# Four gather buffers and two dense chunks moved into the edge loop of a graph network on one core

## The chip, the cores and the metric

The kernel runs on one core of a Trainium2 chip. The metric is the device time of one execution in microseconds. Engines are named as the profile names them: PE is TensorE, DVE VectorE, ACT ScalarE, POOL GpSimd, SP SyncE.

## What is computed

100000 nodes with 64 features each (`x`), 25000 edges from node `src` to node `dst`, sorted by `dst` in the input. Two graph layers follow one another, each added to its input and normalised over the 64 features. Cut to what matters:

```python
# layer 0: edge weights from the similarity of the two transformed nodes
Wh  = h @ W + b
sim = dot(Wh[row], Wh[col]) / max(|Wh[row]| * |Wh[col]|, EPS)      # one number for an edge
base = adj_v * softplus(d0 * deg_v + d1) * (row != col)
prop_pos = segment_sum((base * relu(sim))[:, None] * Wh[col], row)   # prop_neg alike
out0 = scale * (c0 * prop_pos + c1 * prop_neg + c2 * Wh)
x1   = layernorm(x + out0)
# layer 1: an edge network, its sum for a node, and a node network
m   = silu(silu([x1[row], x1[col], edge_attr] @ We1.T + be1) @ We2.T + be2)
agg = segment_sum(m, row)
out = layernorm(x1 + silu([x1, agg] @ Wn1.T + bn1) @ Wn2.T + bn2)
# row = src, col = dst
```

## The kernel before

The work has two kinds. **Dense chunks**: the 100000 nodes are taken in 98 chunks of 1024 rows, as if no node had an edge; each chunk is loaded on SP, goes through a pipeline five steps deep over PE, ACT and DVE, and is stored to the output. **Edges**: the 25000 edges are sorted by `src` on the chip, padded to 196 tiles of 128, and handled in 49 groups of four tiles. Nodes that have edges are computed again with their sums and scattered over the dense result.

The program has these stages, and each engine runs its own instruction stream through them, tied to the others by semaphores.

1. *Start.* POOL gathers the rows `x[dst]` for all 196 tiles (indirect DMAs, L476, into a ring of 9 pieces), while DVE sorts the edges. ACT writes edge attributes into the same pieces, and SP stores each piece of 14 tiles to `edge_rows` in DRAM (`store_rows`). The last 8 stores stand between the first dense loads, by the table `LOADS_FIRST` (L403).
2. *Early stretch.* `early_steps()` runs `EARLY` = 24 steps of the dense pipeline on PE, ACT and DVE before any edge work.
3. *First edge loop*, `body_a`, unrolled for 49 groups and 5 more. For a group, POOL gathers four tiles of `x[src]` (`src_at`) and four of `edge_rows` (`edge_at`) into one buffer `xg` (L479 to L491), 1 us of POOL for each tile. PE transposes the buffer (L606), ACT copies the transposed rows (L824) and takes the edge data out of it (L826, L827, which signals `a_edge`). With that the buffer is free. `Wh`, the similarity, a running sum along the sorted edges (L1271) and its transpose follow, spread over this body and the next two. DVE writes the sums of a group to `sm` in the body two groups later (L1284, `a_sum`), and POOL scatters them to `prop_sums`, four indirect DMAs for a group, six groups behind its gathers (L495 to L499). Between these stand the remaining dense steps: `STEPS` (L91) deals `CHUNKS - EARLY + LAG` = 79 steps to the 49 groups as evenly as whole numbers allow, one or two for each.
4. *Second edge loop*, `body_b`, for 49 groups backwards: POOL gathers the sums of the destination nodes (`dst_at`) into the buffers `pg` and scatters finished rows to the output (L505 to L516), one group's four scatters seven groups behind its gathers.

What sets the order around the change: POOL's stream is fixed. At group 0 it issues the 12 `src_at` gathers of groups 0 to 2, waits for the piece stores, then gathers `edge_at` of group 0, of group 1 and of group 2. From group 3 on it waits before each group until PE and ACT are through with the group three back (`wait(pool, a_xt_ps, i - 2)`, `wait(pool, a_edge, i - 2)`), since the group reuses that buffer. The `pg` buffers are the three `xg` and, as a fourth, a half of `zd[0]` of the dense pipeline. For this reason POOL waits for all of `x1d_set` (L504) ahead of the second loop.

`rows8` holds bias rows as three bf16 parts on the partitions 0, 32 and 64, each repeated 8 times. It is built by DVE ahead of the early stretch (L1069 to L1081). Its fourth kind, `ROW_C`, is used by no matmul.

## Time and profile before

| | us |
|---|---|
| median of 3 runs | 1517.75 |
| the runs | 1517.45 to 1519.02 |
| the profiled execution | 1518.03 |
| its span in the trace | 1516.1 |

The span is the time from the first to the last instruction that the profiler saw on the core; the execution's own time is 1.9 us more. In the page, "busy" is the time in which an engine executes, and the idle time before an instruction is put down to what released it; "issue" is idle time for which the profile shows no wait. For an indirect DMA on POOL the busy time is that of writing its descriptors, and the data lands later. In the timeline each row is: start, duration, engine, line, operation, what it writes and reads, how many were merged, and in brackets the idle time before it with its releaser.

### The profile page before, as it was taken

The numbers are of one execution on the slowest core, as the hardware profiler recorded it, in microseconds if no ns is written. First come the engines' busy times: TensorE is split into PE (matmuls) and PEld (weight loads), VectorE is DVE, ScalarE is ACT, GpSimd is POOL, SyncE is SP. The second block draws the span as 40 slices with busy tenths as digits, with TensorE's granted clock in tenths as the row PEclk, the third lists the DMA queues.
The fourth block names the chain that finished last, engine by engine and source line by source line (L and its number), as shares of the span: only waits on it lengthen the run. The fifth ranks groups of instructions, "written<-read, shape, count | busy, mean of one in ns | idle before, by whom it ended". The sixth has DMA issues, their size and how long they took to land. (4 is left out here: it accounts for less than half of the span.)

```text
span 1516.1 us, 30329 instructions
## 1 busy us (share of the span) xinstructions
PE 1043.3 (69%) x6217; PEld 787.2 (52%) x6217; DVE 1098.6 (72%) x3674; ACT 724.9 (48%) x1527; POOL 1140.4 (75%) x1187
## 2 busy tenths in 40 slices
PE   0114666788888887887787878637777777877773
PEld 0103545666676666666666766524444444544541
DVE  7676666787878887887777787737777777666662
ACT  4002454565565666655564555314445554344441
POOL 7777777667777777777777777777777777777776
PEclk9999999999999999999999899759999999888786
DMA  8984444333333333333333333221111111111110
GB/s 177 386 330 157 140 147 154 102 102 100 104 99 101 106 104 100 100 105 90 102 103 89 96 99 86 73 53 40 39 39 38 38 41 38 35 38 39 34 27 21
DMA packets 130383, 146.69 MB, mean 97 GB/s; under 512 B 77396, under 2 KB 80097, under 8 KB 130118
## 3 DMA queue, kind: packets, MB, share of 16 engines
q1 hardware_dynamic: 78128, 77.98, 16.7%
q0 software_dynamic: 37632, 41.31, 12.5%
q10 hardware_dynamic: 14486, 25.90, 4.6%
q8 instruction: 47, 0.77, 0.2%
q14 instruction: 90, 0.74, 0.2%
HBM read 65.11 MB, written 80.48 MB: 96 GB/s over the span
## 5 line engine op out<-in xcount | busy, mean ns | idle before, releaser
L464 POOL DMA_INDIRECT out_dram<-sm,out_at x196 | 195.7, 999 | 59.7 <-issue 58.8
L456 POOL DMA_INDIRECT xg<-in_x_dram,src_at x196 | 187.6, 957 | 67.0 <-issue 57.6
L460 POOL DMA_INDIRECT prop_sums<-sm,sum_at x196 | 191.7, 978 | 59.7 <-issue 58.5
L456 POOL DMA_INDIRECT y_all<-in_x_dram,dst_i x196 | 189.5, 967 | 60.9 <-issue 59.4
L456 POOL DMA_INDIRECT xg<-edge_rows,edge_at x196 | 185.1, 944 | 59.7 <-issue 58.5
L581 PE MATMUL p_t<-x1t,wt 128*128 128x512 f32 x196 | 108.4, 635 | 101.3 <-ACT x1t L782 101.3
L456 POOL DMA_INDIRECT xg<-prop_sums,dst_at x148 | 142.8, 965 | 46.7 <-issue 46.1
L672 PE MATMUL p_w<-xt,wt 128*128 128x512 f32 x98 | 73.0, 836 | 86.7 <-ACT xt L911 86.7
L773 ACT ACTIVATE sqd<-p_e 128x512 f32<-128x512 f32 x98 | 58.6, 598 | 145.1 <-PE p_e L547 109.5
L547 PEld LDWEIGHTS p_o<-n_w,hd 128*128 128x128 f32 x784 | 111.0, 205 | 4.5
L547 PEld LDWEIGHTS p_e<-z_w,xdt 128*128 128x128 f32 x784 | 110.1, 203 | 4.2
L547 PE MATMUL p_o<-n_w,hd 128*128 128x128 f32 x784 | 111.0, 288 | 0.0
L547 PE MATMUL p_e<-z_w,xdt 128*128 128x128 f32 x784 | 110.0, 286 | 0.0
L789 ACT ACTIVATE hd<-p_t,bn_col 128x512 f32<-128x512 f32 x98 | 67.3, 687 | 80.2 <-PE p_t L581 80.0
L1271 DVE TENSOR_TENSOR_SCAN run<-links,run,p_x 64x512 f32<-64x512 f32 x48 | 61.0, 1272 | 58.8 <-ACT links L855 58.8
L893 ACT ACTIVATE sq<-wh 128x512 f32<-128x512 f32 x49 | 30.9, 630 | 130.4 <-DVE wh L1347 130.4
L581 PEld LDWEIGHTS p_t<-x1t,wt 128*128 128x128 f32 x196 | 29.4, 190 | 122.0 <-issue 122.0
L885 ACT ACTIVATE x1d<-p_w,be_col 128x512 f32<-128x512 f32 x49 | 33.7, 687 | 115.9 <-PE p_w L674 115.9
L674 PEld LDWEIGHTS p_w<-vd,wt 128*128 128x128 f32 x392 | 70.1, 252 | 35.3 <-issue 35.3
L1163 DVE TENSOR_TENSOR vd<-p_o,x1d 128x512 f32<-128x512 f32 x98 | 67.8, 692 | 16.6 <-PE p_o L547 16.0
L1175 DVE TENSOR_REDUCE raw<-sqv 128x8 f32<-128x512 f32 x98 | 66.6, 679 | 16.4 <-ACT sqv L796 16.4
L1150 DVE TENSOR_TENSOR x1d<-zd,p_z 128x512 f32<-128x512 f32 x98 | 67.4, 688 | 14.5 <-DVE p_z L1134 11.5
(240 smaller groups left out, 2983.1 us busy)
## 6 DMA issues: line engine op xcount, KB each, us to landing
prop_sums<-y_all SPq DMA_DIRECT2D x49, 512.0 KB, 6.4
xd<-in_x_dram SPq DMA_DIRECT2D x98, 256.0 KB
out_dram<-od ACTq DMA_DIRECT2D x98, 256.0 KB
edge_rows<-y_all SPq DMA_DIRECT2D x14, 686.0 KB, 4.3
prop_sorted<-sm SPq DMA_DIRECT2D x49, 128.0 KB
xd<-prop_sorted SPq DMA_DIRECT2D x25, 128.0 KB, 2.2
y_all<-in_x_dram,dst_i POOLq DMA_INDIRECT x196, 3.5
xg<-in_x_dram,src_at POOLq DMA_INDIRECT x196
```

Of the source, the lines that this page charges most:

```text
L456: nc.gpsimd.indirect_dma_start(to, None, table, bass.IndirectOffsetOnAxis(ap=index, axis=0))\
L460: nc.gpsimd.indirect_dma_start(table, bass.IndirectOffsetOnAxis(ap=index, axis=0), of, None)\
L464: nc.gpsimd.indirect_dma_start(table, bass.IndirectOffsetOnAxis(ap=index, axis=0), of, None, bounds_check=N - 1, oob_is_err=False).then_in ...
L547: last_mm = mm(p[:, s], left[:, s], right, start=False, stop=k == 3)
L581: mm(p_t[:, :], wt[:, 7, :], x1t[:, :], start=True, stop=True).then_inc(hd_ps, 1)
L672: mm(p_w[:, :], wt[:, 0, :], xt[q][:, :], start=True, stop=False)
L674: last_mm = mm(p_w[:, j * P:(j + 1) * P], wt[:, 1 + j, :], eft, start=False, stop=j == G - 1)
L789: A(hd[:, :], p_t[:, :], ACT.Silu, bias=bn1_col[:, :]).then_inc(hd_set, 1)
L1150: TT(r8(x1d[(EARLY + c) % 2]), r8(zd[(EARLY + c) % 2]), bc(roots_at[:, V1], F), ALU.mult).then_inc(x1d_set, 1)
L1163: TT(vd[(EARLY + c) % 2][:, :], p_o[:, :], x1d[(EARLY + c) % 2][:, :], ALU.add).then_inc(vd_set, 1)
L1175: V.tensor_reduce(raw[:, V2], r8(sqv), AXX, ALU.add).then_inc(var2_set, 1)
L1271: TTS(run[1 - q][:, :], links[:, :], p_x[0:F, :], 0.0 if isinstance(i, int) and i == 1 else run[q][:, G * P - 1:G * P], ALU.mult, ALU.add)\
```

## The change

`EARLY` becomes 22, so the early stretch runs 22 steps and `STEPS` deals 81 steps to the 49 groups: 32 groups have two, 17 have one (30 and 19 before). The last two entries of `LOADS_FIRST` each move one load forward. There are four buffers `xg`, all waits and indices on them go by four, and the fourth takes the place of `zd[0]` among the `pg`; the wait on `x1d_set` goes. `ROW_C` is dropped from `rows8`, `part_b`, `part` and `left`.

```diff
-    EARLY = 24
+    EARLY = 22
...
-        ROW_Z, ROW_N2, ROW_WH, ROW_C = range(4)
+        ROW_Z, ROW_N2, ROW_WH = range(3)
         ones_b = sb("ones_b", [65, P], BF16)
-        rows8 = sb("rows8", [65, 4, R, F], BF16)
+        rows8 = sb("rows8", [65, 3, R, F], BF16)
...
-        xg = [sb(f"xg{q}", [P, G, ROW + F]) for q in range(3)]
+        xg = [sb(f"xg{q}", [P, G, ROW + F]) for q in range(4)]
...
-        pg = [a[:, :, 0:F] for a in xg] + [zd[0][:, 0:G * F].rearrange("p (g f) -> p g f", g=G)]
+        pg = [a[:, :, 0:F] for a in xg]
...
-            LOADS_FIRST = (3, 6, 8, 11, 14, 16, 19, 21)
+            LOADS_FIRST = (3, 6, 8, 11, 14, 16, 18, 20)
...
-                q = i % 3
+                q = i % 4
                 if i < GROUPS:
-                    wait(pool, a_xt_ps, i - 2)
-                    wait(pool, a_edge, i - 2)
-                    for n in range(i, i + 3 if i == 0 else i if i < 3 else i + 1):
+                    wait(pool, a_xt_ps, i - 3)
+                    wait(pool, a_edge, i - 3)
+                    for n in range(i, i + 4 if i == 0 else i if i < 4 else i + 1):
                         for j, t in enumerate(tiles(n)):
-                            gather(xg[n % 3][:, j, ROW:ROW + F], x, src_at[:, t:t + 1], a_xg[n % 3])
+                            gather(xg[n % 4][:, j, ROW:ROW + F], x, src_at[:, t:t + 1], a_xg[n % 4])
...
-            pool.wait_ge(x1d_set, CHUNKS)
...
-                    wait(pe, a_xg[i % 3], (i // 3 + 1) * (32 * G))
+                    wait(pe, a_xg[r], (k + 1) * (32 * G))
...
-            for kind, of in ((ROW_Z, zrow), (ROW_N2, bn2_c), (ROW_WH, brow), (ROW_C, brow_c)):
+            for kind, of in ((ROW_Z, zrow), (ROW_N2, bn2_c), (ROW_WH, brow)):
                 t = ch.mark(V.tensor_copy(left[:, kind, :], of[:, :]))
...
-                                         left[p0:p0 + 1, :, :].unsqueeze(2).to_broadcast([1, 4, R, F]))
+                                         left[p0:p0 + 1, :, :].unsqueeze(2).to_broadcast([1, 3, R, F]))
```

On POOL, at the start of the first edge loop, the rows read before (one row is four DMAs, one for a tile):

```order
L456 DMA xg0<-in_x_dram,src_at 128x64 x4
L456 DMA xg1<-in_x_dram,src_at 128x64 x4
L456 DMA xg2<-in_x_dram,src_at 128x64 x4
L456 DMA xg0<-edge_rows,edge_at 128x98 x4
L456 DMA xg1<-edge_rows,edge_at 128x98 x4
L456 DMA xg2<-edge_rows,edge_at 128x98 x4
L456 DMA xg0<-in_x_dram,src_at 128x64 x4
```

and now:

```order
L456 DMA xg0<-in_x_dram,src_at 128x64 x4
L456 DMA xg1<-in_x_dram,src_at 128x64 x4
L456 DMA xg2<-in_x_dram,src_at 128x64 x4
L456 DMA xg3<-in_x_dram,src_at 128x64 x4
L456 DMA xg0<-edge_rows,edge_at 128x98 x4
L456 DMA xg1<-edge_rows,edge_at 128x98 x4
L456 DMA xg2<-edge_rows,edge_at 128x98 x4
L456 DMA xg3<-edge_rows,edge_at 128x98 x4
L456 DMA xg0<-in_x_dram,src_at 128x64 x4
```

Eight more DMAs stand ahead of the first reuse of `xg0`, and four more ahead of the last `edge_at` gather of group 0.

On PE, the end of the body of group 7 before; `p_x<-ident,msgl` is the transpose that ends the edge work of a body, and the next body begins with L606:

```order
L540 MATMUL p_o<-rows,ones_b 128x512
L547 MATMUL p_o<-n_w,hd 128x128 x4
L645 MATMUL p_s<-centre,run 128x64 x4
L653 MATMUL p_x<-ident,msgl 128x128 x4
L606 MATMUL p_t<-ident,xg 128x128 x4
```

and now, where the lines are one less:

```order
L539 MATMUL p_o<-rows,ones_b 128x512
L546 MATMUL p_o<-n_w,hd 128x128 x4
L539 MATMUL p_e<-rows,ones_b 128x512
L546 MATMUL p_e<-z_w,xdt 128x128 x4
L572 MATMUL p_x<-ident,x1d 128x128 x4
L555 MATMUL p_d<-ident,xd 128x128 x4
L580 MATMUL p_t<-x1t,wt 128x512
L644 MATMUL p_s<-centre,run 128x64 x4
L652 MATMUL p_x<-ident,msgl 128x128 x4
L539 MATMUL p_o<-rows,ones_b 128x512
L546 MATMUL p_o<-n_w,hd 128x128 x4
L605 MATMUL p_t<-ident,xg 128x128 x4
```

A second dense step stands in the body of group 7, the first group whose number of steps differs.

## Rows read from the trace of the kernel before

**Rows 1.** The page: busy time of each engine, share of the span, instructions.
```profile
PE 1043.3 (69%) x6217; PEld 787.2 (52%) x6217; DVE 1098.6 (72%) x3674; ACT 724.9 (48%) x1527; POOL 1140.4 (75%) x1187
```
**Rows 2.** The page's groups: busy and mean ns | idle before and its releaser.
```profile
L456 POOL DMA_INDIRECT xg<-in_x_dram,src_at x196 | 187.6, 957 | 67.0 <-issue 57.6
L460 POOL DMA_INDIRECT prop_sums<-sm,sum_at x196 | 191.7, 978 | 59.7 <-issue 58.5
```
**Rows 3.** Timeline of POOL, 253 to 352 us: start, duration, [idle before].
```profile
253.63 0.94 POOL L456 DMA_INDIRECT xg<-in_x_dram,src_at  x1 [0.30 <-issue]
...
282.35 0.94 POOL L456 DMA_INDIRECT xg<-edge_rows,edge_at  x1 [0.30 <-issue]
286.53 0.94 POOL L456 DMA_INDIRECT xg<-in_x_dram,src_at  x1 [3.24 <-ACT dst_at L827]
...
309.20 0.94 POOL L456 DMA_INDIRECT xg<-in_x_dram,src_at  x1 [3.00 <-ACT dst_at L827]
...
334.95 0.98 POOL L456 DMA_INDIRECT xg<-in_x_dram,src_at  x1 [0.94 <-ACT dst_at L827]
...
351.12 0.99 POOL L456 DMA_INDIRECT xg<-in_x_dram,src_at  x1 [1.28 <-ACT dst_at L827]
```
**Rows 4.** Timeline of POOL, the first gather of the second loop.
```profile
1006.05 0.98 POOL L456 DMA_INDIRECT xg<-prop_sums,dst_at  x1 [1.96 <-issue]
```
**Rows 5.** Timeline of PE: first dense transposes, a late early step, group 0.
```profile
131.38 1.09 PE L556 MATMUL p_d<-ident,xd 128*128 128x128 f32 x4 [19.46 <-DVE n_w L1089]
...
268.66 1.05 PE L547 MATMUL p_o<-n_w,hd 128*128 128x128 f32 x8
...
284.08 0.60 PE L606 MATMUL p_t<-ident,xg 128*128 128x128 f32 x4
```
**Rows 6.** Timeline of ACT: the copy that marks bodies 0, 3, 5, 6, 28, 48.
```profile
284.87 0.59 ACT L824 COPY xt<-p_t 128x512 f32<-128x512 f32 x1 [2.15 <-PE p_t L606]
...
317.46 0.58 ACT L824 COPY xt<-p_t 128x512 f32<-128x512 f32 x1
...
349.41 0.59 ACT L824 COPY xt<-p_t 128x512 f32<-128x512 f32 x1
...
359.80 0.58 ACT L824 COPY xt<-p_t 128x512 f32<-128x512 f32 x1
...
671.26 0.59 ACT L824 COPY xt<-p_t 128x512 f32<-128x512 f32 x1
...
971.49 0.58 ACT L824 COPY xt<-p_t 128x512 f32<-128x512 f32 x1 [0.43 <-PE p_t L606]
```
**Rows 7.** Timelines of POOL and PE: group 48, last gather and first transposes.
```profile
967.42 0.94 POOL L456 DMA_INDIRECT xg<-edge_rows,edge_at  x1 [0.30 <-issue]
...
970.74 0.60 PE L606 MATMUL p_t<-ident,xg 128*128 128x128 f32 x4
```
**Rows 8.** Timelines of DVE and POOL: sums of groups 2 and 47, scatter 47.
```profile
350.98 0.41 DVE L1284 TENSOR_TENSOR sm<-p_s,last 128x256 f32<-128x256 f32 x1
...
992.99 0.39 DVE L1284 TENSOR_TENSOR sm<-p_s,last 128x256 f32<-128x256 f32 x1
...
994.21 0.97 POOL L460 DMA_INDIRECT prop_sums<-sm,sum_at  x1 [0.30 <-issue]
```
**Rows 9.** Timelines of POOL and DVE, 123 to 130 us.
```profile
123.34 1.75 POOL L456 DMA_INDIRECT y_all<-in_x_dram,dst_i  x1 [0.30 <-issue]
125.40 1.94 POOL L456 DMA_INDIRECT y_all<-in_x_dram,dst_i  x1 [0.30 <-issue]
127.64 1.79 POOL L456 DMA_INDIRECT y_all<-in_x_dram,dst_i  x1 [0.30 <-issue]
129.73 0.94 POOL L456 DMA_INDIRECT y_all<-in_x_dram,dst_i  x1 [0.30 <-issue]
...
125.30 1.22 DVE L1073 CAST rows<-left 1x2048 bf16<-1x2048 f32 x1
```
**Rows 10.** The last dense scalings (L1150) in the window 940 to 1005 us.
```profile
L1150 DVE TENSOR_TENSOR x1d<-zd,p_z x3: 687/689/689, 940.1 to 958.9; 128x512 f32<-128x512 f32 x3
```
**Rows 11.** Timelines of DVE and POOL: group 0's result and its scatter.
```profile
1043.89 0.42 DVE L1339 TENSOR_TENSOR sm<-p_o,ry 128x256 f32<-128x256 f32 x1
...
1046.31 1.02 POOL L464 DMA_INDIRECT out_dram<-sm,out_at  x1 [0.31 <-issue]
```

More of the change, by code:

```diff
@@ L149, in gnn @@
         PARTS = (0, 32, 64)
-        ROW_Z, ROW_N2, ROW_WH, ROW_C = range(4)
+        ROW_Z, ROW_N2, ROW_WH = range(3)
         ones_b = sb("ones_b", [65, P], BF16)
-        rows8 = sb("rows8", [65, 4, R, F], BF16)
-        part_b = sb("part_b", [P, 4, F], BF16)
-        part = sb("part", [P, 4, F])
-        left = sb("left", [P, 4, F])
+        rows8 = sb("rows8", [65, 3, R, F], BF16)
+        part_b = sb("part_b", [P, 3, F], BF16)
+        part = sb("part", [P, 3, F])
+        left = sb("left", [P, 3, F])
         rmean = sb("rmean", [P, 3])
@@ L270, in gnn @@
         od_set = sem("od_set"); od_out = sem("od_out")
-        a_edge = sem("a_edge"); a_xg = [sem(f"a_xg{k}") for k in range(3)]
+        a_edge = sem("a_edge"); a_xg = [sem(f"a_xg{k}") for k in range(4)]
         a_xt_ps = sem("a_xt_ps"); a_xt = sem("a_xt"); a_wh_ps = sem("a_wh_ps"); a_wh = sem("a_wh")
@@ L605, in body_a @@
                     for j in range(G):
-                        last_mm = tr(p_t[:, j * P:(j + 1) * P], xg[i % 3][:, j, META:META + 2 * F], ident[:, :])
+                        last_mm = tr(p_t[:, j * P:(j + 1) * P], xg[r][:, j, META:META + 2 * F], ident[:, :])
                     last_mm.then_inc(a_xt_ps, 1)
@@ L824, in body_a @@
                     nc.scalar.copy(xt[0][:, :], p_t[:, :]).then_inc(a_xt, 1)
-                    wait(act, a_xg[i % 3], (i // 3 + 1) * (32 * G))
-                    nc.scalar.copy(edge[:, grp(i), :], xg[i % 3][:, :, 0:EF + 1])
-                    nc.scalar.copy(dst_at[:, grp(i)], xg[i % 3][:, :, EF + 1].bitcast(I32)).then_inc(a_edge, 1)
+                    wait(act, a_xg[r], (k + 1) * (32 * G))
+                    nc.scalar.copy(edge[:, grp(i), :], xg[r][:, :, 0:EF + 1])
+                    nc.scalar.copy(dst_at[:, grp(i)], xg[r][:, :, EF + 1].bitcast(I32)).then_inc(a_edge, 1)
                 dense_sq(k, steps[0])
```

## The prediction

> **What bounds the kernel now.** I read the busy shares first: POOL is busy 1140.4 us of a span of 1516.1 [rows 1]. That looks like 75% but is nearly everything, because all its work is 1176 indirect DMAs (six sets of 196) and the groups show about 0.3 us of "issue" idle before each [rows 2]. In the timeline of POOL, 23 issues lie between 253.63 and 282.35 with no gap in them [rows 3], 1.249 us each; 1176 x 1.249 is 1469 us of the 1516. POOL is the bound from the first microseconds to the last, and the other engines matter only where POOL waits for them. So the second view is that same timeline searched for idle stretches above the usual 0.30. There are five of any size after the start: 3.24, 3.00, 0.94 and 1.28 us in the first 70 us of the edge loop [rows 3], and 1.96 us where the second loop begins [rows 4]. The first four name ACT's copy of dst_at on L827 as what ended them, and that is the copy that signals a_edge. It says that a buffer xg is free.
>
> Third, why is ACT late there? PE's transposes of group 0 (L606) start at 284.08, directly behind the early stretch of dense chunks [rows 5], while POOL had filled all three buffers by 283.3 (282.35 plus 0.94) [rows 3]. I follow the body of each group by its copy on L824 [rows 6]. A body with one dense step takes 10.39 us (349.41 to 359.80). From body 3 (317.46) to body 28 (671.26) there are 25 bodies, 16 with two steps and 9 with one: (353.80 - 9 x 10.39) / 16 = 16.27 us for two steps. POOL needs 12 issues, 15.2 us, for a group. The bodies are faster on average, so POOL's waits die out, and later it is the bodies that wait for landings.
>
> **The change part by part.**
>
> *The fourth buffer.* POOL issues 16 gathers by src_at and then 16 by edge_at before it first needs a free buffer: 253.63 + 32 x 1.249 = 293.6 instead of 283.6. Later it waits for the body four groups back, not three. The other side of this: the last gather of group 0 is now the 20th instead of the 16th, so it is issued at 253.63 + 19 x 1.249 = 277.4. For the last group PE started 970.74 - 967.42 = 3.3 us after the issue of such a gather, as soon as its previous work let it [rows 7]. Body 0 can therefore start on PE at 280.7, and on ACT 0.8 later, at 281.5 (before 284.87).
>
> *22 early chunks.* The last early step in after is the step whose p_o matmuls stand at 268.66 before [rows 5] and end about 1 us later. So two chunks fewer would free PE some 14 us sooner, at 269.7, but body 0 can only use 284.08 - 280.7 = 3.4 us of that. For 11 us PE has nothing to do. Thus of this edit 3.4 us of earlier bodies is left, and the two chunks now cost 2 x (16.27 - 10.39) = 11.8 us inside the edge loop.
>
> *What POOL then meets.* With bodies 3.4 us earlier and the same durations (the first extra step lies in group 7), a_edge of group 0 comes about 282.4, wanted at 293.6. By the same counting the next waits for a buffer have 8 us or more. The closest point becomes a scatter. POOL reaches that of group 2 behind 72 gathers (groups 0 to 8) and 8 scatters of 1.28 us each [rows 2]: 253.63 + 72 x 1.249 + 8 x 1.28 = 353.8. Its sums were written at 351.39 before [rows 8] and would be at 348.0: 5.8 us of slack. After that each group adds slack, until the extra steps eat some. All four waits go: 2.94 + 2.70 + 0.64 + 0.98 = **7.26 us** over the 0.30 between issues.
>
> *Does the gain survive the end of the loop?* Before, body 48 began at 971.49, held by its landing [rows 6]. Running free it would have begun at 284.9 + 32.6 (bodies 0 to 2) + 28 x 16.27 + 17 x 10.39 = 949.7, so 22 us in hand. After, 30 bodies of two steps and 15 of one lie between: 281.5 + 32.6 + 644.0 = 958.1, while the landing comes 7.9 us (with the next term) earlier, at 963.6. **5.5 us** stay in hand. POOL's scatter of group 47 began at 994.21 with its sums written at 993.38 [rows 8]: 0.83 us more. So the chain of bodies may lose 6.3 us over 48 groups before POOL stands at the end. The tail behind the last landing has the same work and shifts as a whole.
>
> *Dropping ROW_C.* The rows that build rows8 shrink to three quarters: one memset, three casts on L1073 and small copies. That takes 3 x 0.3 us of casts and some more off VectorE's way to the early stretch, hidden behind the 11 us that PE will be idle. But something else shows. POOL issues take 0.94 us; three take 1.75, 1.94 and 1.79, and these are the three that overlap the casts, of which one stands in the rows [rows 9]. That is 2.66 us of POOL, and POOL is the bound. Casts of three quarters should return a quarter of it, 0.66 us; bounds are 0 (the delay is fixed per collision) and 0.9 (the delay ends with the cast: 3 x 0.3). I take **0.66**, near the middle.
>
> The Trainium skill (SBUF — State Buffer, section SBUF: two separate sides) says that descriptors for POOL's DMAs are not written while VectorE holds the shared port pair in a fast two-port mode, and that the loser waits out the whole instruction. By that the term would be the upper bound, and the time 0.2 us lower; the trace agrees in kind, with the three long issues.
>
> *pg without zd[0], and the wait on x1d_set gone.* The last dense scaling (L1150) starts at 958.9 [rows 10], 47 us before POOL gets there at 1004. The 1.96 us belongs to the scatters' landings (a_acc), which stays. Worth nothing. The second loop issues the same 392 DMAs; its first scatter at 1046.31 had its data at 1044.31 [rows 11], so 2.0 us of slack hanging on POOL's own first gather, which shifts along.
>
> *Loads and stores on SP.* Each of the last two piece stores now stands one chunk load sooner, so a load may queue behind a wait for a piece that is landing. The last such gather is issued just ahead of 253.63, so SP is free again by about 257, and any delay of an early step falls into the 11 us of PE idle. Without that cover it would cost at most the 3.3 us of a landing. POOL asks for the last store only behind its 16th gather, at 273.6. Nothing.
>
> **The sum.** 7.26 + 0.66 = 7.92. Against the profiled execution: span 1516.1 - 7.9 = 1508.2, time 1518.0 - 7.9 = 1510.1. Its time was 0.28 above the median of the runs, 1517.75, so **1509.8 us** by the median.
>
> **The rivals.**
>
> 1. *The bodies don't catch up and POOL stands at the end.* Two-step bodies vary with TensorE's clock, and 6.3 us in hand over 48 bodies is 0.13 us each. For it: before, the margin was 22 us and nobody could see this. Against: the number already is an average with the dips in it. Losing 8 to 10 us would give stalls of 2 to 4: 1512 to 1514.
>
> 2. *The idle PE starts the loop slow.* After 19.46 us of idle, four transposes took 1.09 us; four such take 0.60 in the running loop [rows 5], about half the rate, and dense work went on at the slow rate for some steps. Here 11 us of idle stand ahead of body 0. If one body's PE work doubles, bodies come some 5 us later: the slack of 5.8 and the 5.5 at the end just cover it, 1509.8 still or a little more. If two do (10 us), POOL waits 4 us at the scatters of the first groups or at the end, not both: 1514. The Trainium skill (TensorE: Matmul & The Clock Gate, section What's actually happening) has it that an idle array is held at 1.2 GHz and activity releases it to 2.4; it speaks against this change, as only the kernel after has such an idle stretch there.
>
> 3. *The edge loop becomes bound by the bodies: slower.* One mechanism: the 11.8 us of added dense work come on top of bodies that run longer because PE never rests. Each body of a group from 3 on must be 0.14 us longer to reach POOL at all, 0.32 to eat the gain (6.3 + 7.9 = 14.2 us over 45), and 0.38 to be slower by 0.2%: 1521 and above. For it: two-step bodies are longer than POOL's 15.2 us already. Against: the mean in after is (32 x 16.27 + 17 x 10.39) / 49 = 14.2.
>
> 4. *It doesn't do what it says.* If the four waits came from the queue of DMAs and not from the buffers, they stay and only the casts' part is left: 1517.1. Against: all four waits name ACT's copy, and the wait for a buffer is what the code has at just these points.
>
> **How the numbers follow.** Chances: forecast 0.68 (1508.4 to 1511.5), rival 1 0.16, rival 2 with a stall 0.08, rival 3 0.04, rival 4 0.04. What a measurement here can tell from no change is about 0.2%, 3 us, so faster means below 1514.7: the forecast, rival 1 and most of rival 2, 0.89; the same 0.07; slower 0.04. The range: low end 1508.4 by the whole 0.9 for the casts and half a microsecond of scatter between runs (the three runs of before spread 1.6, mostly upward); high end 1514.0, taking in rival 1 and most of 2. About 0.1 is left above.
>
> **What would show it.** In POOL's timeline of the changed kernel: no idle above 0.4 us between 254 and the end of the edge loop (right), or one at a scatter near 353 (rival 2), or one at the scatters of groups 46 to 48 (rival 1). PE idle for about 11 us ahead of the first L605, which starts at 280.7. Three long issues of 1.5 to 1.7 us near 123. The bodies of groups 30 to 40 still running behind their landings. The second loop's first gather at 998.1. The forecast is wrong if a wait of POOL of 2 us or more stands anywhere in the edge loop.

## The result, and the profile after

| | before | after |
|---|---|---|
| median of 3 runs, us | 1517.75 | 1508.83 |
| the runs | 1517.45 to 1519.02 | 1508.15 to 1508.91 |
| the profiled execution | 1518.03 | 1508.15 |
| its span | 1516.1 | 1506.2 |

The ratio of the times is 0.9938, with a 95% interval of 0.9915 to 0.9960: the changed kernel is faster by 0.4 to 0.9%. By that ratio it takes 0.9938 x 1517.75 = 1508.3 us, 1.5 us less than forecast and just below the low end of the range; the median of its own three runs is 1.0 us below the forecast.

Since POOL is the bound from end to end, its timeline can be cut at a few of its instructions and each piece compared. The four pieces add up to the span:

| stretch of POOL's timeline | before | after | gained | forecast |
|---|---|---|---|---|
| start of the span to POOL's first issue | 4.43 | 4.32 | 0.11 | 0 |
| to the first gather by src_at | 249.20 | 247.43 | 1.77 | 0.66 |
| first edge loop, to the second loop's first gather | 752.42 | 745.08 | 7.34 | 7.26 |
| second loop, to the end of the span | 510.05 | 509.37 | 0.68 | 0 |
| sum | 1516.10 | 1506.20 | 9.90 | 7.92 |

The edge loop did what was forecast. The surplus stands in the second row, where the casts are, and in the last one, which the repetitions below show to be scatter.

The page after, answering [rows 1] and [rows 2] (busy us and share; then busy us, mean ns | idle before and its releaser):

```profile
PE 1039.1 (69%) x6217; PEld 780.2 (52%) x6217; DVE 1100.0 (73%) x3673; ACT 726.3 (48%) x1527; POOL 1137.9 (76%) x1187
...
L460 POOL DMA_INDIRECT prop_sums<-sm,sum_at x196 | 191.7, 978 | 59.7 <-issue 57.9
...
L456 POOL DMA_INDIRECT xg<-in_x_dram,src_at x196 | 187.6, 957 | 59.7 <-issue 59.1
```

The idle time ahead of the src_at gathers was 67.0 us for 196 and is 59.7, the same as ahead of the scatters: what is left is 0.3 us for each issue. The difference of 7.3 us is the forecast term of 7.26. POOL's own timeline (start, duration, idle before) at the places of [rows 3], [rows 8] and [rows 4]:

```profile
251.75 0.94 POOL L456 DMA_INDIRECT xg<-in_x_dram,src_at  x1 [0.30 <-issue]
...
275.46 0.94 POOL L456 DMA_INDIRECT xg<-edge_rows,edge_at  x1 [0.30 <-issue]
...
291.70 0.94 POOL L456 DMA_INDIRECT xg<-in_x_dram,src_at  x1 [0.31 <-issue]
...
352.02 1.00 POOL L460 DMA_INDIRECT prop_sums<-sm,sum_at  x1 [0.30 <-issue]
...
985.01 0.97 POOL L460 DMA_INDIRECT prop_sums<-sm,sum_at  x1 [0.30 <-issue]
...
996.83 0.98 POOL L456 DMA_INDIRECT xg<-prop_sums,dst_at  x1 [1.94 <-issue]
```

The gather at 291.70 is the first that needs a buffer back, and it doesn't wait. No idle stretch above 0.32 us is left in the edge loop, and the 1.94 us ahead of the second loop stayed, as forecast. The two scatters are the closest points; VectorE had written their sums at 347.27 and 983.18:

```profile
346.86 0.41 DVE L1283 TENSOR_TENSOR sm<-p_s,last 128x256 f32<-128x256 f32 x1
...
982.79 0.39 DVE L1283 TENSOR_TENSOR sm<-p_s,last 128x256 f32<-128x256 f32 x1
```

That is 4.75 us of slack at the scatter of group 2 (forecast 5.8) and 1.83 us at the scatter of group 47.

TensorE and ScalarE around group 0, and the copies that mark bodies 0, 1, 3, 38 and 48 (compare [rows 5] and [rows 6]):

```profile
270.98 1.05 PE L546 MATMUL p_o<-n_w,hd 128*128 128x128 f32 x8
...
278.18 1.08 PE L605 MATMUL p_t<-ident,xg 128*128 128x128 f32 x4 [6.14 <-DMA xg<-edge_rows,edge_at]
...
279.45 0.59 ACT L823 COPY xt<-p_t 128x512 f32<-128x512 f32 x1 [8.94 <-PE p_t L605]
...
288.45 0.58 ACT L823 COPY xt<-p_t 128x512 f32<-128x512 f32 x1 [0.87 <-PE p_t L605]
...
313.14 0.58 ACT L823 COPY xt<-p_t 128x512 f32<-128x512 f32 x1
...
810.11 0.58 ACT L823 COPY xt<-p_t 128x512 f32<-128x512 f32 x1 [0.69 <-PE p_t L605]
...
961.91 0.59 ACT L823 COPY xt<-p_t 128x512 f32<-128x512 f32 x1 [1.29 <-PE p_t L605]
```

PE now waits for a landing ahead of body 0, and starts 2.7 us behind the issue at 275.46. From 810.11 on the bodies are spaced by POOL's 15.2 us, so in this execution they have caught up with the landings at group 38, and body 48 is held by its landing, as before. (In the repetition e11 they catch up only at group 47.)

### The profile page after: what moved, and what is told of

Same layout as the page of the kernel before. It is cut to its first block and busy times, and to the rows that moved or that the text cites. A ratio compares the mean times of both kernels' runs of the same rounds, so it can differ in the third digit from the quotient of the medians.

```text
span 1506.2 us, 30329 instructions
## 1 busy us (share of the span) xinstructions
PE 1039.1 (69%) x6217; PEld 780.2 (52%) x6217; DVE 1100.0 (73%) x3673; ACT 726.3 (48%) x1527; POOL 1137.9 (76%) x1187
## 5 line engine op out<-in xcount | busy, mean ns | idle before, releaser
L460 POOL DMA_INDIRECT prop_sums<-sm,sum_at x196 | 191.7, 978 | 59.7 <-issue 57.9
L456 POOL DMA_INDIRECT xg<-prop_sums,dst_at x196 | 188.9, 964 | 61.4 <-issue 61.0
L456 POOL DMA_INDIRECT xg<-in_x_dram,src_at x196 | 187.6, 957 | 59.7 <-issue 59.1
L456 POOL DMA_INDIRECT xg<-edge_rows,edge_at x196 | 185.0, 944 | 59.7 <-issue 59.4
L671 PE MATMUL p_w<-xt,wt 128*128 128x512 f32 x98 | 57.0, 665 | 86.8 <-ACT xt L910 86.8
L673 PEld LDWEIGHTS p_w<-vd,wt 128*128 128x128 f32 x392 | 66.2, 241 | 25.6 <-issue 25.6
```

The costliest lines, as they stand in the source:

```text
L456: nc.gpsimd.indirect_dma_start(to, None, table, bass.IndirectOffsetOnAxis(ap=index, axis=0))\
L460: nc.gpsimd.indirect_dma_start(table, bass.IndirectOffsetOnAxis(ap=index, axis=0), of, None)\
L673: last_mm = mm(p_w[:, j * P:(j + 1) * P], wt[:, 1 + j, :], eft, start=False, stop=j == G - 1)
```

## The experiments

Each kernel was timed four to ten times in alternation with runs of the kernel before on the same chip, and the ratio is to those. The median of the kernel before was 1517.5 to 1519.4 us in these sets, so times of different sets are compared by their ratios. "The first loop" and "the second loop" are the third and fourth row of the table above.

**The four waits.** The first question is which of the two edits removed them.

*e1_buffers_24*: the changed kernel with the early stretch as it was. (ROW_C stays out here; *e3_no_row_c* below shows that dropping it removes no wait.)

```diff
-    EARLY = 22
+    EARLY = 24
-            LOADS_FIRST = (3, 6, 8, 11, 14, 16, 18, 20)
+            LOADS_FIRST = (3, 6, 8, 11, 14, 16, 19, 21)
```

> The changed kernel with EARLY = 24 and the old LOADS_FIRST: four buffers and no ROW_C, early stretch as before. Theory (the fourth buffer by itself removes the four waits, since POOL needs the first free buffer 10 us later): body 0 on ACT near 285, POOL's closest point is the scatter of group 2 with under 1 us of slack, stalls of 0 to 1 us in all, second loop's first gather at 997 to 998, time 1508.5 to 1510. Rival (buffers and the shorter early stretch are both needed): 2 us or more of waits left at the start of the edge loop, 1511 to 1513.

Measured: 1510.81 us (1509.63 to 1513.53), ratio 0.9949 (0.9929 to 0.9968), span 1508.2. Body 0 is marked at 284.31, as late as before, and POOL waits nowhere in the first loop, which takes 745.21 us. The fourth buffer alone is enough. Its span is 2.0 us above the changed kernel's although the first two stretches are no longer: 2.5 us more stand in the second loop, where e11 shows such differences to be scatter.

*e2_early_only*: the kernel before with the early stretch of the change; three buffers, ROW_C kept.

```diff
-    EARLY = 24
+    EARLY = 22
-            LOADS_FIRST = (3, 6, 8, 11, 14, 16, 19, 21)
+            LOADS_FIRST = (3, 6, 8, 11, 14, 16, 18, 20)
```

> The kernel before with EARLY = 22 and the new LOADS_FIRST alone: three buffers, rows8 with four kinds. Theory (either part is enough): group 0 lands at 275.7, body 0 starts 8 us sooner than before, POOL's wait at group 3 goes and the others shrink to 0 to 1.5 us in all; casts and the three long issues stay; time 1517.8 - 7.3 = 1510.5, up to 1512. Rival (only the fourth buffer removes the waits): 1517.

Measured: 1511.31 us (1510.21 to 1512.23), ratio 0.9947 (0.9930 to 0.9964), span 1509.4. Body 0 is marked at 275.75. All that is left of the waits in POOL's timeline is 0.22 us over the usual 0.30, at this gather:

```profile
343.46 0.98 POOL L456 DMA_INDIRECT xg<-in_x_dram,src_at  x1 [0.52 <-issue]
```

The first loop takes 745.27 us. So the shorter early stretch alone is enough too: the two edits remove the same waits, and their gains don't add.

*e8_three_buffers_22*: EARLY = 22 and no ROW_C, with three buffers; the changed kernel without its fourth buffer.

```diff
-        xg = [sb(f"xg{q}", [P, G, ROW + F]) for q in range(4)]
+        xg = [sb(f"xg{q}", [P, G, ROW + F]) for q in range(3)]
```

> The kernel before with EARLY = 22, the new LOADS_FIRST and no ROW_C: all of the change but the fourth buffer. Theory (POOL 1.5 to 1.9 us earlier by the casts runs into the waits that were 0.2 us in e2, so without the fourth buffer the casts' gain is lost again): waits of 1.5 to 2.5 us near group 8, time 1510 to 1511.3. Rival (three buffers are enough): 1508.8.

Measured: 1508.72 us (1508.12 to 1509.15), ratio 0.9939 (0.9922 to 0.9955), span 1506.8, no wait in the first loop, 745.10 us for it. By the ratio that is the changed kernel's time to 0.2 us (0.9938 there). My theory fell: I had POOL run ahead of bodies that stay where they are. They don't stay, as PE's timeline shows:

```profile
273.33 1.09 PE L606 MATMUL p_t<-ident,xg 128*128 128x128 f32 x4 [2.88 <-DMA xg<-edge_rows,edge_at]
```

With PE free this early, body 0 hangs on a landing, so it comes forward with POOL; and with three buffers that landing belongs to the 16th issue, not the 20th, so body 0 starts 4.9 us sooner than with four. At EARLY = 22 the fourth buffer buys nothing that these runs can tell.

**The length of the early stretch.** The three kernels differ from the changed one in these two numbers alone.

*e7_early26*:

```diff
-    EARLY = 22
+    EARLY = 26
```

(with LOADS_FIRST as before the change)

> The changed kernel with EARLY = 26 and the old LOADS_FIRST. Theory (on this side POOL waits for the end of the early stretch once its four buffers are full): body 0 on ACT near 297.4, POOL waits 7.4 us at group 4 and 4 us more in the next groups, 11.5 in all, time 1519 to 1521, above the kernel before. Rival (a fourth buffer makes the length of the early stretch indifferent): 1508.8.

Measured: 1521.42 us (1519.86 to 1524.09), ratio 1.0030 (1.0018 to 1.0041), span 1517.9. Body 0 is marked at 296.84, and POOL waits four times again, 11.5 us in all over the usual: 6.92 and 2.98 for a buffer, then 0.79 and 0.80 at scatters, for sums. The first:

```profile
298.51 0.94 POOL L456 DMA_INDIRECT xg<-in_x_dram,src_at  x1 [7.21 <-ACT dst_at L826]
```

*e5_early20*:

```diff
-    EARLY = 22
+    EARLY = 20
-            LOADS_FIRST = (3, 6, 8, 11, 14, 16, 18, 20)
+            LOADS_FIRST = (3, 6, 8, 11, 14, 15, 17, 18)
```

> The changed kernel with EARLY = 20 (83 steps dealt to the 49 groups, LOADS_FIRST (3, 6, 8, 11, 14, 15, 17, 18)). Theory (the bodies' catch-up is the limit on this side, 10.25 us for a body with one step and 16.2 for two; body 0 hangs on its landing either way): two more steps in the loop add 12 us to the bodies, of which some 8 are in hand; POOL stands 2 to 5 us at the scatters of groups 45 to 47, time 1511 to 1514. Rival (the loop has reserve for it): 1508.8.

Measured: 1513.67 us (1508.21 to 1515.26), ratio 0.9963 (0.9948 to 0.9978), span 1513.3. In the profiled run POOL waits at the end of the loop, for the sums of the last groups:

```profile
982.97 0.96 POOL L460 DMA_INDIRECT prop_sums<-sm,sum_at  x1 [3.50 <-DVE sm L1283]
...
991.40 0.97 POOL L460 DMA_INDIRECT prop_sums<-sm,sum_at  x1 [3.65 <-DVE sm L1283]
```

Body 48 is marked at 970.19, 8.3 us later than in the changed kernel. This is rival 1, two chunks further on. One of its six runs took 1508.21 us, no more than the changed kernel, so it can't have had much of these waits. That points to a kernel on the edge, where small differences between executions decide; only one of the runs has a trace.

*e6_early18*:

```diff
-    EARLY = 22
+    EARLY = 18
-            LOADS_FIRST = (3, 6, 8, 11, 14, 16, 18, 20)
+            LOADS_FIRST = (3, 6, 8, 10, 12, 14, 15, 16)
```

> The changed kernel with EARLY = 18 (85 steps). Theory as for EARLY = 20: four more steps than in the changed kernel add 24 us to the bodies, POOL stands 14 to 18 us at the last scatters of the first loop, time 1522 to 1527, slower than the kernel before. Rival (the loop has reserve): 1508.8 to 1512.

Measured: 1522.99 us (1520.13 to 1529.68), ratio 1.0041 (1.0025 to 1.0056), span 1521.9. The waits at the end of the loop are 4.86, 6.86 and 3.35 us, 15.1 in all, and the loop takes 760.19. Two more chunks added 15.1 - 6.5 = 8.6 us to the waits of the profiled run: once the bodies end last, the dense work costs most of its 11.8 us (estimated in the prediction). This is what rival 3 looks like.

**The casts.** The second row of the table gained 1.77 us, not 0.66.

*e3_no_row_c*: the kernel before with ROW_C dropped and nothing else.

```diff
-        ROW_Z, ROW_N2, ROW_WH, ROW_C = range(4)
+        ROW_Z, ROW_N2, ROW_WH = range(3)
-            for kind, of in ((ROW_Z, zrow), (ROW_N2, bn2_c), (ROW_WH, brow), (ROW_C, brow_c)):
+            for kind, of in ((ROW_Z, zrow), (ROW_N2, bn2_c), (ROW_WH, brow)):
```

(and 4 to 3 in the four tiles)

> The kernel before without ROW_C alone: three buffers, EARLY = 24. Both theories of the casts expect POOL's first gather by src_at near 251.8 instead of 253.6 and casts of 1.74 us. Theory (POOL's gain is lost again in its first wait, as body 0 hangs on the early stretch and not on POOL): that wait is 5 us instead of 3.24, time 1517.3 to 1518.3. Rival (the gain adds up): 1515.9.

Measured: 1518.91 us (1517.53 to 1520.01), ratio 0.9999 (0.9989 to 1.0009), span 1518.0. POOL reaches the first gather by src_at after 247.36 us, as in the changed kernel, 1.8 us less than before. None of it arrives at the end. POOL's timeline, at the places of [rows 3]:

```profile
285.91 0.94 POOL L456 DMA_INDIRECT xg<-in_x_dram,src_at  x1 [4.74 <-ACT dst_at L827]
...
308.57 0.94 POOL L456 DMA_INDIRECT xg<-in_x_dram,src_at  x1 [2.98 <-ACT dst_at L827]
...
334.34 0.99 POOL L456 DMA_INDIRECT xg<-in_x_dram,src_at  x1 [0.95 <-ACT dst_at L827]
...
352.02 0.99 POOL L456 DMA_INDIRECT xg<-in_x_dram,src_at  x1 [2.82 <-ACT dst_at L827]
```

POOL is early, body 0 still comes behind 24 dense chunks, and the first wait grows from 3.24 to 4.74. The waits over the usual come to 10.3 us instead of 7.26. The last one grew too, by 1.5, and body 5 is where that comes from:

```profile
350.32 0.59 ACT L824 COPY xt<-p_t 128x512 f32<-128x512 f32 x1 [0.94 <-PE p_t L606]
```

That is 0.9 us later than before (349.41 in [rows 6]), since the body ahead of it took 17.68 us instead of 16.15, with a granted clock of 0.73 over 344.0 to 350.3 us, where the kernel before had 1.00; and POOL came 0.6 earlier. So the same edit is worth nothing alone. Beside EARLY = 22 it is worth 1.5 us in the second row (e8 against e2, 247.32 against 248.82), and 1.8 from before to after.

The timelines of the changed kernel show what the gain comes from (POOL and DVE, 121 to 127 us; compare [rows 9]):

```profile
123.22 1.71 POOL L456 DMA_INDIRECT y_all<-in_x_dram,dst_i  x1 [0.30 <-issue]
125.23 0.94 POOL L456 DMA_INDIRECT y_all<-in_x_dram,dst_i  x1 [0.30 <-issue]
126.48 0.94 POOL L456 DMA_INDIRECT y_all<-in_x_dram,dst_i  x1 [0.30 <-issue]
...
122.20 1.74 DVE L1072 CAST rows<-left 1x1536 bf16<-1x1536 f32 x1
123.87 0.24 DVE L1076 CAST part_b<-left 128x192 bf16<-128x192 f32 x1
124.21 0.26 DVE L1077 CAST part<-part_b 128x192 f32<-128x192 bf16 x1
...
125.04 1.74 DVE L1072 CAST rows<-left 1x1536 bf16<-1x1536 f32 x1
```

The casts have three quarters of the elements and take *longer*: 1.74 us against 1.22, which is 0.9 elements per ns instead of 1.7. And the issue at 125.23 lies wholly inside such a cast and takes its plain 0.94 us, where the one at 125.40 before took 1.94. The slow cast leaves POOL alone. The one long issue that is left, 1.71 us, has the two small copies behind the cast in it. Summed over the 196 y_all gathers, the issues took 189.46 us before and take 187.68 now; that is the 1.77 of the table but for rounding.

The Trainium skill (VectorE: DVE Perf Modes, section Mode 2×_2P — use both read ports for one tensor) says that the mode in which one tensor uses both read ports wants the outermost dimension that isn't 1 to be even, or odd and equal on both sides. Here the source's is 3 (its next one is the repetition over 8), while the destination can be merged into one run of 1536, so the mode is lost; by the 1.74 us the trace agrees, and the next run tests it. That the destination counts as one run is my reading of the shapes; *e12_odd_small_casts* below bears it out, where two elements of padding, which stop the rows from forming one run, are all that changes and the small copies slow down.

*e4_even_casts*: the changed kernel, with the repetition as the outermost dimension, so that it is 8.

```diff
-                rows_ins = V.tensor_copy(rows8[p0:p0 + 1, :, :, :],
-                                         left[p0:p0 + 1, :, :].unsqueeze(2).to_broadcast([1, 3, R, F]))
+                rows_ins = V.tensor_copy(rows8[p0:p0 + 1, :, :, :].rearrange("a k r f -> a r k f"),
+                                         left[p0:p0 + 1, :, :].unsqueeze(1).to_broadcast([1, R, 3, F]))
```

> The changed kernel with the three casts to rows8 written with the 8 repeats as outermost dimension in place of the 3 kinds; the same 1536 elements. Theory (an even outermost dimension lets the cast run at two elements per cycle, and in that mode it holds POOL up): casts near 0.95 us, two or three POOL issues of 1.4 to 1.7 us near 123 to 129, first gather by src_at 1 to 1.4 us later than in the changed kernel (251.75), time 1509.8 to 1510.3. Rival (the two long issues vanished for another reason, a smaller or later cast): casts of any length, first gather at 251.8, time 1508.8.

Measured: 1509.47 us (1509.03 to 1510.01), ratio 0.9935 (0.9918 to 0.9951), span 1507.8. The casts are fast and the long issues are back:

```profile
121.93 1.49 POOL L456 DMA_INDIRECT y_all<-in_x_dram,dst_i  x1 [0.30 <-issue]
...
123.72 1.58 POOL L456 DMA_INDIRECT y_all<-in_x_dram,dst_i  x1 [0.31 <-issue]
...
126.86 1.38 POOL L456 DMA_INDIRECT y_all<-in_x_dram,dst_i  x1 [0.30 <-issue]
...
124.22 0.95 DVE L1072 CAST rows<-left 1x1536 bf16<-1x1536 f32 x1
126.46 0.95 DVE L1072 CAST rows<-left 1x1536 bf16<-1x1536 f32 x1
```

The same elements, the same output, and only the order of the dimensions changed: 1.74 us became 0.95, and the 196 issues went from 187.68 to 188.24 us. The mechanism holds. The price is 0.56 us in the second row of the table, and not the 1 to 1.4 I expected; that is too little for the whole time to show, and the ratios of the two don't tell them apart.

*e9_slow_casts*: e2 with its casts of 2048 elements written as an addition of a zero from SBUF, which takes a second operand.

```diff
-                rows_ins = V.tensor_copy(rows8[p0:p0 + 1, :, :, :],
-                                         left[p0:p0 + 1, :, :].unsqueeze(2).to_broadcast([1, 4, R, F]))
+                rows_ins = TT(rows8[p0:p0 + 1, :, :, :],
+                              left[p0:p0 + 1, :, :].unsqueeze(2).to_broadcast([1, 4, R, F]),
+                              zero_col[p0:p0 + 1, :].unsqueeze(2).unsqueeze(3).to_broadcast([1, 4, R, F]), ALU.add)
```

> The kernel of e2 (EARLY = 22, three buffers, four kinds in rows8) with the three casts written as an addition of zero: the same 2048 elements in a form that takes one element per cycle. Theory (the mode of the cast holds POOL up, not its size or length): the three instructions take some 2.2 us each, longer than any cast so far, and yet the two long POOL issues beside the second and third go; first gather by src_at near 251.7 instead of 252.97; time 1508.8 to 1510, 1.3 less than e2. Rival (length or data volume counts): long issues stay or grow, first gather at 253 or later, 1511 or more.

Measured: 1512.04 us (1511.80 to 1513.61), ratio 0.9965 (0.9953 to 0.9978), span 1509.8. The addition is slow, and POOL is held up more than by the fast casts, with issues of 2.39, 3.00 and 2.09 us:

```profile
125.79 3.00 POOL L456 DMA_INDIRECT y_all<-in_x_dram,dst_i  x1 [0.31 <-issue]
...
125.69 2.28 DVE L1073 TENSOR_TENSOR rows<-left,zero_col 1x2048 bf16<-1x2048 f32 x1
```

POOL reaches the first gather by src_at after 251.23 us, 2.4 later than in e2: the rival's side of the expectation. The theory "only the fast mode blocks POOL" fell. A slow instruction with one operand in SBUF doesn't block it (125.23 in the changed kernel), a slow one with two does. The times even give a rule for an issue that begins inside such an instruction. Here the addition ends at 127.97 and the issue at 128.79, 0.82 later. Before, the cast of [rows 9] ended at 126.52 and the issue of 125.40 at 127.34, 0.82 later as well, and in e4 the cast of 126.46 ended at 127.41 and the issue of 126.86 at 128.23 or 0.82 later. An issue takes 0.94, so by this about 0.12 us in it stands still until VectorE's instruction has ended, and then does the rest. Two issues ended later than that, 1.01 us behind the first cast before (the issue of 123.34) and 1.02 behind the first addition here (the issue of 2.39 us); both have two small fast copies in what is left of them.

The Trainium skill (SBUF — State Buffer, section Who interferes with whom) says that an operation on two tensors takes only the read side of the shared ports and so should not hold up the writing of descriptors, and it marks this as inferred; the 3.00 us here speak against it for these DMAs. The same section also has it that an instruction with two SBUF inputs contends with a GpSimd instruction that reads SBUF, and an indirect DMA has its row numbers in SBUF (`dst_i`). By that rule the long issue is what one would expect; that the issue's reading of the row numbers is what waits is argued, and no run here shows it.

*e10_no_fast_casts*: e8 with the two small copies between the casts written as additions of zero as well.

```diff
-                    ch.step(V.tensor_copy(part_b[:, :, :], left[:, :, :]))
-                    ch.step(V.tensor_copy(part[:, :, :], part_b[:, :, :]))
+                    none = zero_col[:, :].unsqueeze(2).to_broadcast([P, 3, F])
+                    ch.step(TT(part_b[:, :, :], left[:, :, :], none, ALU.add))
+                    ch.step(TT(part[:, :, :], part_b[:, :, :], none, ALU.add))
```

> The kernel of e8 (EARLY = 22, three buffers, three kinds) with the four small copies into part_b and part also written as additions of zero. Theory (the one long issue left, 1.71 us near 123, is held up by these small fast copies behind the first cast): it drops below 1.2 us, the first gather by src_at comes 0.5 to 0.8 us earlier than in e8 relative to the first issue of POOL, time 1508.0 to 1508.7. Rival (the subtraction on two SBUF operands behind them holds it up): the 1.7 us issue stays, same time as e8.

Measured: 1508.01 us (1507.77 to 1508.34), ratio 0.9934 (0.9918 to 0.9951), span 1506.4. The one long issue stays, at 1.81 us, so this run doesn't tell the theory from its rival: the additions have two operands in SBUF, and e9 shows that such an instruction holds POOL up too. The rival doesn't fit the times, though. The issue begins at 123.07 and would be over at 124.01, and the subtraction begins at 124.62. The 0.7 us below e8's median are not in the stretch that was edited (247.18 us against 247.32).

*e12_odd_small_casts*: e8 with a gap of two columns in `part_b`, so that the small copies too have 3 as their outermost dimension on one side and a merged run on the other.

```diff
-        part_b = sb("part_b", [P, 3, F], BF16)
+        part_b = sb("part_b", [P, 3, F + 2], BF16)
-                    ch.step(V.tensor_copy(part_b[:, :, :], left[:, :, :]))
-                    ch.step(V.tensor_copy(part[:, :, :], part_b[:, :, :]))
+                    ch.step(V.tensor_copy(part_b[:, :, 0:F], left[:, :, :]))
+                    ch.step(V.tensor_copy(part[:, :, :], part_b[:, :, 0:F]))
```

> The kernel of e8 with two elements of padding in each row of part_b, so that the four small copies (192 elements) have 3 rows on one side and one run of 192 on the other, and like the large casts can't run at two elements per cycle; one source each. Theory (what holds POOL up is an instruction of VectorE that takes a second port to SBUF: a copy in the two-element mode, or one with two operands in SBUF, as e9 has shown): the small copies take longer (0.3 to 0.4 us), and the 1.71 us issue near 123 shrinks to 0.95 to 1.4, what stays being the subtraction with two operands; from POOL's first issue to its first gather by src_at 246.9 to 247.2 instead of 247.32. Rival (the subtraction alone holds it up): 1.71 stays. The time changes by less than a measurement can tell either way, 1508 to 1509.

Measured: 1508.15 us (1507.91 to 1508.78), ratio 0.9933 (0.9916 to 0.9950), span 1506.2. POOL and DVE in the same place:

```profile
123.09 0.94 POOL L456 DMA_INDIRECT y_all<-in_x_dram,dst_i  x1 [0.30 <-issue]
124.34 0.94 POOL L456 DMA_INDIRECT y_all<-in_x_dram,dst_i  x1 [0.31 <-issue]
...
123.74 0.33 DVE L1077 CAST part_b<-left 128x192 bf16<-128x192 f32 x1
124.17 0.35 DVE L1078 CAST part<-part_b 128x192 f32<-128x192 bf16 x1
124.63 0.36 DVE L1079 TENSOR_TENSOR left<-left,part 128x192 f32<-128x192 f32 x1
```

The copies are slower (0.33 and 0.35 for 0.24 and 0.26) and no long issue is left beside the casts. The 196 issues take 186.80 us, 0.88 less than in the changed kernel and 2.66 less than before, with none above 1.14 us, and POOL reaches the first gather by src_at after 246.56 us, 0.76 less than in e8. So the last long issue came from two copies of a quarter of a microsecond. That piece is the shortest of all kernels here; by the whole time this one can't be told from the changed kernel.

**The scatter between executions.** *e11_changed_again* is the changed kernel, unedited.

> The changed kernel once more, beside e9 and e10 on one chip. Both theories: 1508.8, no wait of POOL in the first loop, first gather by src_at near 251.7, casts of 1.74 us, one long issue of 1.71; what it shows is how far the second loop (first gather to the end of the span: 510.05 before, 509.37 in the changed kernel) varies from run to run, some 1 us expected.

Measured: 1508.60 us (1507.79 to 1510.07), ratio 0.9937 (0.9920 to 0.9954), in the profiled execution a span of 1508.1. The stretch to the first src_at gather is again 247.34, the first loop 745.54, the second 511.08. In the first loop POOL waits once, for the sums of group 47, by 0.57 us over the usual, and PE's bodies meet a landing only at group 47:

```profile
985.21 0.96 POOL L460 DMA_INDIRECT prop_sums<-sm,sum_at  x1 [0.87 <-DVE sm L1283]
...
945.76 0.63 PE L605 MATMUL p_t<-ident,xg 128*128 128x128 f32 x4 [0.40 <-DMA xg<-edge_rows,edge_at]
```

The two-step bodies from 3 to 37 took 16.49 us in this execution on the average, and 16.21 in the first one. So the changed kernel itself already touches what rival 1 describes.

In all 14 traces the second loop takes from 509.34 us (e9) to 511.83 (e1), with the same 392 DMAs, so a difference of 0.68 between two of them says nothing. Most of the spread lies in the issues' own durations (384.0 to 386.4 us in all), the rest in one wait of up to 0.7 us over the usual near its start.

## Why the prediction was right, and where it was off

*The bound.* POOL bounds the kernel throughout. The four stretches of its timeline are the span, so they hold all 9.9 us. In every experiment the second and third row of the table moved as POOL's long issues and waits did; the second loop adds up to 2.5 us of scatter to the spans.

*The fourth buffer and the 22 chunks.* All four waits went, 7.26 us by forecast and 7.34 in the loop. That they named the right cause is shown by e1 and e2, which remove them by the buffer and by the shorter stretch (e1 also lacks ROW_C, but by e3 that removes none); rival 4 is out. What the prediction didn't say is that either edit would have done. It treated them as parts of one gain, and the counting it used ("wanted at 293.6", bodies "3.4 us earlier") would have shown it if done for each edit alone.

*The tail.* From body 3 to body 37 the bodies took 10.28 us with one step and 16.21 with two (10.39 and 16.27 forecast). Of the ten bodies from 38 to 47 seven have two steps: running free, body 48 would have come at 810.11 + 7 x 16.21 + 3 x 10.28 = 954.4, and it came at 961.91. So 7.5 us were in hand in this execution instead of 5.5. In e11, the same kernel, nothing was: POOL waited 0.57 us for the sums of group 47. The forecast of "5.5 us" was thus an average with more scatter around it than margin, and that hardly any time was lost there is in part luck; a loss of microseconds by rival 1 needed two chunks more, as e5 shows. The bodies caught up at group 38 in the one execution and at 47 in the other, where the forecast had them behind their landings in groups 30 to 40 and no longer at the end.

*Body 0 and the idle PE.* The order of events was right and the sizes less so. The last early step's p_o matmuls stand at 270.98, and not 268.66. The stretch started at 131.94 instead of 131.38, behind the longer casts on VectorE; the other 1.8 us are no more than two executions differ by, since in e11 the same matmuls stand at 269.02. Body 0 started on PE at 278.18, and not 280.7, because POOL came 1.9 us earlier and the landing took 2.7 us instead of 3.3. So PE was idle for 6.1 us, and not 11 (7.8 in e11).

*Rival 2, the slow start.* It happened, at a fifth of the price I gave it. PE's windows (us, busy and instructions, granted clock, DMA share, GB/s) show the slow one and the next:

```profile
278.00:284.00 6.00, 5.56 (x23) 0.54 0.20 42
284.00:290.00 6.00, 6.00 (x49) 1.00 0.52 133
```

The granted clock is 0.54 over the first, near the lower level of 1.2 GHz, and 1.00, the full 2.4 GHz, over the second. Body 0 took 288.45 - 279.45 = 9.00 us. Before, body 1 was marked at

```profile
292.77 0.58 ACT L824 COPY xt<-p_t 128x512 f32<-128x512 f32 x1 [0.87 <-PE p_t L606]
```

so that body 0 took 292.77 - 284.87 = 7.90, and 7.90 in e1 too, where PE isn't idle ahead of it. The slow clock cost 1.1 us, since a body is only partly PE's time. It went into the slack at the scatter of group 2: 4.75 us instead of 5.8. The Trainium skill (TensorE: Matmul & The Clock Gate, section What's actually happening) has an idle array at 1.2 GHz; the trace agrees, but the time that it puts at risk wasn't lost, as nothing on POOL waited for body 0.

*The step that failed.* It is the term for ROW_C: "Casts of three quarters should return a quarter of it, 0.66 us; bounds are 0 (the delay is fixed per collision) and 0.9". Measured: 1.77. The row behind it was read rightly (three long issues beside three casts), and the error was to scale the delay with the number of elements. The cast of a 1536-element tile is not three quarters of that of 2048 in the trace, but 1.74 us against 1.22. Its outermost dimension is odd, it runs at about half the rate (0.9 elements per ns for 1.7), and in that form it blocks nothing. The sign "Three long issues of 1.5 to 1.7 us" failed too: one of 1.71 stands there. The upper bound should have been the whole 2.66 us, that all collisions end; e12 got just that. By 1.77 in place of 0.66 the forecast would have been 1508.7 by the median.

*ROW_C's other part*, "hidden behind the 11 us that PE will be idle", was right in that nothing waited, and wrong in its sign: VectorE's way to the early stretch became longer (131.94 against 131.38, and 129.41 in e4, where the casts are fast).

*The second loop* gained 0.68 in the two profiled executions. It was forecast at nothing, and e11 with 511.08 says that nothing is right. The wait on x1d_set and the new `pg` showed no effect: e8 has neither change and takes 509.8 us. The loads and stores on SP were never edited alone, and nothing in the traces points to them.

*The range.* Its low end is worked out wrongly. The whole 0.9 us for the casts is taken off a forecast that already holds 0.66 of it; by its own terms it would be 1509.8 - 0.24 - 0.5 = 1509.1, and not 1508.4. So the range was wider than its reasons, and the time by the ratio still fell below it. It was too narrow for two reasons: the term for the casts was capped at 0.9, and half a microsecond was allowed for scatter, where the second loop alone varies by 2.5 us among 14 traces.

## What to carry to other kernels

When one engine is the bound, a wait in it often has two cures, deeper buffers or earlier work on the other side; cost each alone before adding them up. Then look at how the other engine is tied: an edit that brings the bound engine forward is lost at the next wait if that wait hangs on something that doesn't move (e3), and is kept if the other engine itself waits for the bound engine's landings (e8). Moving dense chunks out of a free stretch into a loop has a plateau between two cliffs (against 22 chunks, 26 cost 13 to 14 us, 24 at most 2, 20 about 4 to 5, 18 about 14 to 16), so read the margin at both ends, and in more than one execution. And where VectorE works beside POOL's DMA issues, don't scale a collision by elements: ask which form the instruction will have once the shape has changed.

## What the runs showed of the hardware

An indirect gather's issue on POOL takes 0.94 us in the median of the 196 into y_all, and a scatter's 0.98 to 1.00 in the mean, with 0.30 us between issues. (Besides the long ones named here, some of the 196 take 0.99 to 1.16 us, 15 to 20 in each trace; what lengthens those wasn't followed up.) An issue can be held up by copies that run at 1.6 to 1.7 elements per ns (1.22 us for 2048, 0.95 for 1536), by a pair of small copies of 0.24 and 0.26 us, and by additions with both operands in SBUF (2.28 us for 2048). It isn't held up by copies of 1536 elements in 1.74 us, nor by small ones in 0.33 and 0.35. An issue that begins inside an instruction that blocks ends 0.82 us behind that instruction in the three cases above, and 1.01 or 1.02 behind it in the two that have small copies in them, so the delay is up to the whole of the instruction.

The same shows in the second loop, where such additions are part of the work. Before the change:

```profile
1336.26 1.25 POOL L464 DMA_INDIRECT out_dram<-sm,out_at  x1 [0.30 <-issue]
...
1336.20 0.42 DVE L1347 TENSOR_TENSOR wh<-zd,y_all 128x256 f32<-128x256 f32 x1 [0.88 <-DMA zd<-prop_sums,dst_at]
```

The addition ends at 1336.62, and the issue 0.89 later. Between 1010 and 1490 us there are nine such issues of 1.12 us or more before and seven after, all begun 0.05 to 0.16 us behind the start of this addition; they cost 0.1 to 0.3 us each. The issues that begin ahead of the addition, or less than 0.05 us behind its start, take 1.02 us or less.

What an instruction does that begins within an issue stays open. The two fast copies of the changed kernel, begun 0.65 and 0.99 us into the issue of 123.22, lengthened it by 0.77 us, which is more than they last, and additions in the same places in e10 did so by 0.87. The next pair of the changed kernel did nothing:

```profile
126.81 0.26 DVE L1076 CAST part_b<-left 128x192 bf16<-128x192 f32 x1
127.17 0.34 DVE L1077 CAST part<-part_b 128x192 f32<-128x192 bf16 x1
```

They begin 0.33 and 0.69 us into the issue of 126.48, which takes its plain 0.94; it is the second copy that is longer, 0.34 instead of 0.26. In e10 an addition begun 0.43 us and a subtraction begun 0.10 us into an issue cost nothing either, nor did the subtraction begun 0.29 us into the issue of 124.34 in e12. In e11 and e1 the first pair cost 0.46 and 0.47 us where it cost 0.77 here. So a form that can block isn't enough: how the two fall in time decides as well, by a rule that these runs don't give.
